# A recurrent mixer with a mixture of experts: a new order for the first group, with shared weight splits and extra matmuls

**Trace summary.** How to read it: one execution, slowest core, us unless ns; L and a number is a source line. 1 busy time by engine, 2 the same in 40 slices (tenths; PEclk the granted TensorE clock), 3 DMA queues, 4 the chain that set the end, 5 groups by cost and what they waited for, 6 DMA issues and landing times.

```text
span 458.2 us, 9042 instructions
## 1 busy us (share of the span) xinstructions
PE 405.0 (88%) x3664; PEld 356.0 (78%) x3664; DVE 347.1 (76%) x638; ACT 215.1 (47%) x369; POOL 136.6 (30%) x139
## 2 busy tenths in 40 slices
PE   0019547999999999999999999999999999999996
PEld 0017436888888889888889888888988898888885
DVE  4888996889966996699858996699669984754332
ACT  6917704592347533582448334652348334433331
POOL 1110302332442234323432234223432333223332
PEclk9999977999999999999999999999999999999999
DMA  8993330000000000000000000000000000000000
GB/s 288 379 379 119 108 106 1 1 1 1 24 1 1 2 24 2 1 1 24 3 0 2 1 24 1 2 0 24 1 2 1 1 24 1 1 1 25 0 2 24
DMA packets 9178, 18.45 MB, mean 40 GB/s; under 512 B 944, under 2 KB 2992, under 8 KB 9136
## 3 DMA queue, kind: packets, MB, share of 16 engines
q1 hardware_dynamic: 8848, 17.83, 11.0%
q10 hardware_dynamic: 288, 0.04, 0.0%
HBM read 15.77 MB, written 2.10 MB: 39 GB/s over the span
## 4 chain that ended last, share of the span: by engine, by line
PE 73%; DVE 19%; issue 3%; ACT 2%; POOL 1%; DMA 1%; POOLq 0%; DVEq 0%
PE ps_u L723 23%; PE ps_g L723 23%; PE ps_acc L738 22%; DVE w_lo L522 2%; DVE act L508 2%; DVE sums L458 2%; DVE ps_u L551 1%; DVE hidden L554 1%; PE ps_b L680 1%; PE ps_b L672 1%; PE ps_kT L662 1%; ACT E L245 1%; DVE sums L448 1%; DVE sums L445 1%; DMA x_nat<-in_x 1%
## 5 line engine op out<-in xcount | busy, mean ns | idle before, releaser
L363 POOL TENSOR_TENSOR h_lo<-hidden,h_hi 128x512 f16<-128x512 f32 x96 | 119.6, 1246 | 287.1 <-ACT h_hi L290 287.0
L290 ACT CAST h_hi<-hidden 128x512 f16<-128x512 f32 x96 | 59.0, 615 | 169.6 <-DVE hidden L554 152.5
L551 DVE TENSOR_TENSOR ps_u<-ps_u,comb_of 128x512 f32<-128x512 f32 x91 | 63.2, 695 | 74.6 <-PE ps_u L723 72.6
L723 PE MATMUL ps_g<-x_hi,w_hi 128*128 128x256 f16 x384 | 105.8, 275 | 6.2 <-DVE w_lo L522 6.2
L738 PE MATMUL ps_acc<-h_hi,w_hi 128*128 128x256 f16 x384 | 105.5, 275 | 2.7 <-POOL h_lo L363 2.7
L723 PE MATMUL ps_g<-x_lo,w_hi 128*128 128x256 f16 x384 | 105.9, 276 | 0.0
L723 PE MATMUL ps_g<-x_hi,w_lo 128*128 128x256 f16 x384 | 105.9, 276 | 0.0
L738 PE MATMUL ps_acc<-h_lo,w_hi 128*128 128x256 f16 x384 | 105.5, 275 | 0.0
L723 PE MATMUL ps_u<-x_hi,w_hi 128*128 128x256 f16 x384 | 105.4, 275 | 0.0
L738 PE MATMUL ps_acc<-h_hi,w_lo 128*128 128x256 f16 x384 | 105.4, 275 | 0.0
L723 PE MATMUL ps_u<-x_lo,w_hi 128*128 128x256 f16 x384 | 105.4, 274 | 0.0
(11 more groups left out here) (96 smaller groups left out, 455.4 us busy)
## 6 DMA issues: line engine op xcount, KB each, us to landing
w_stage<-in_weights SPq DMA_DIRECT2D x24, 384.0 KB, 5.1
out_y<-xT SPq DMA_DIRECT2D x8, 256.0 KB, 2.0
x_nat<-in_x SPq DMA_DIRECT2D x1, 1536.0 KB, 13.8
ctxT<-in_ctx SPq DMA_DIRECT2D x1, 1536.0 KB, 17.4
xT<-in_xt SPq DMA_DIRECT2D x1, 1536.0 KB, 14.6
x_nat<-in_x SPq DMA_DIRECT2D x2, 256.0 KB, 4.5
ctxT<-in_ctx SPq DMA_DIRECT2D x2, 256.0 KB, 6.8
xT<-in_xt SPq DMA_DIRECT2D x2, 256.0 KB, 8.1
```

Of the source, the lines that this page charges most:

```text
L290: nc.scalar.copy(h_hi[:, n % SR, :], hidden[:, n % HR, :]).then_inc(hh_ready, 1)
L363: nc.gpsimd.tensor_tensor(h_lo[:, n % SR, :], hidden[:, n % HR, :], h_hi[:, n % SR, :], ALU.subtract).then_inc(hl_ready, 1)
L551: nc.vector.tensor_tensor(tiles(u), tiles(u), rows_of(n), ALU.mult).then_inc(cu_ready, 1)
L723: last = nc.tensor.matmul(bank[:, n % 2, k * PT:(k + 1) * PT], w[:, at:at + P], xx[:, g % XR, tok], start=(kh == 0 and i == 0), stop=(kh = ...
```

**Old kernel.**

| what | number |
|---|---|
| median of three runs | 460.0 us |
| profiled execution | 459.95 us |
| its span | 458.2 us |
| PE busy | 405.0 us (88%) |
| VectorE busy | 347.1 us (76%) |
| ScalarE busy | 215.1 us (47%) |
| GpSimd busy | 136.6 us (30%) |
| `h_lo` on GpSimd, 128x512 | 96 times, mean 1246 ns |
| `w_stage` loads | 24 of 384 KB |

**Computes.**

```python
B, T, C = 16, 128, 256              # 32 experts, inner size 96, top 8
# x = x + tanh(g_xattn) * wkv(layernorm(x), ctx), per channel over t:
q = max(pp, u + k_t); e1 = exp(pp - q); e2 = exp(u + k_t - q)
y_t = (e1 * aa + e2 * v_t) / (e1 * bb + e2)
q2 = max(pp + w, k_t); e1b = exp(pp + w - q2); e2b = exp(k_t - q2)
aa, bb, pp = e1b * aa + e2b * v_t, e1b * bb + e2b, q2
# x = x + tanh(g_ffn) * moe(layernorm(x)):
probs = softmax(x @ gate_weight.T); topv, topi = top_k(probs, 8)
# weights under TAU are dropped, the rest normalised to c_e
for w_gu, w_d, c_e in experts:       # all 32 experts are computed
    g, u = split(x @ w_gu.T)
    acc = acc + (silu(g) * u) @ w_d.T * c_e
```

**Patch.** Pair 0's relus move from ScalarE to VectorE, and its exponentials are taken in four pieces. Low weight parts are made by GpSimd for 16 tiles and by VectorE for eight (`ON_DVE`); for the former ScalarE also scales the staged tile in place. Units 0 to 4 lose their special form: every unit applies the routing weights to `u`, and the down block of unit n-2 follows the gate-up block of unit n. Pair 1's scans move behind the units. The weight ring has 12 places instead of 10, and fewer loads come ahead of pair 1's inputs. TensorE gets 16 matmuls before, and 6 behind, the transposes of `xn2` of pair 0; nothing reads their results.

```diff
-RING = 10
-HR = 6
+RING = 12
+HR = 3
-EARLY = 5
...
-OFF = dict(stats1=-20, norm1=-19, kT=-17, pp=-17, D=-16, relus=-15, exps=-14, kvev=-13,
-           aa=-12, adds=-11, recip0=-10, recip1=-9, x2=-8, nat=-7, stats2=-6, norm2=-5,
-           xnT=-4, xh=-4, xl=-4, lg=-3, pre=-3, exp_r=-2, post=-2, cT=-1, comb=0)
-TILES_EARLY = 10
-TILES_AT = {0: [10], 1: [11], 2: [12, 13], 3: [14, 15], 4: [16, 17], 5: [18, 19], 6: [20, 21], 7: [22, 23]}
+OFF = dict(stats1=-20, norm1=-19, kT=-17, pp=-17, D=-16, relus=-15, exps=-14, kvev=-12,
+           aa=-11, adds=-10, recip0=-9, recip1=-8, x2=-7, nat=-6, stats2=-6, norm2=-5,
+           xnT=-4, xh=-4, xl=-4, lg=-3, pre=-3, exp_r=-2, post=-2, cT=0, comb=0)
+ON_DVE = (7, 8, 9, 15, 17, 19, 21, 23)
+TILES_EARLY = 11
+TILES_AT = {0: [11], 1: [12], 2: [13], 3: [14], 4: [15, 16], 5: [17, 18], 6: [19], 7: [20, 21], 8: [22, 23]}
...
-            nc.scalar.activation(w_hi[:, wcol(j)], stage, ACT.Copy, scale=WSCALE).then_inc(wh_ready, 1)
+            ins = nc.scalar.activation(w_hi[:, wcol(j)], stage, ACT.Copy, scale=WSCALE)
+            if j not in ON_DVE:
+                ins = nc.scalar.activation(stage, stage, ACT.Copy, scale=WSCALE)
+            ins.then_inc(wh_ready, 1)
...
+        def first_exps(act):
+
+            for k, (i, sign) in enumerate(((1, -1.0), (2, 1.0), (3, 1.0), (0, -1.0))):
+                act.wait_ge(relu0_step, k + 1)
+                nc.scalar.activation(E[:, i, :], E[:, i, :], ACT.Exp, scale=sign).then_inc(e0_step, 1)
...
+        def weight_low(pool, j):
+            pool.wait_ge(wh_ready, j + 1)
+            nc.gpsimd.tensor_tensor(w_lo[:, wcol(j)], w_stage[:, j % RING, :], w_hi[:, wcol(j)],
+                                    ALU.subtract).then_inc(wl_pool, 1)
...
             rs_1(0)
             rs_1(1)
+            for j in range(2):
+                weight_low(pool, j)
+            pool.wait_ge(num_ready, 1)
+            for j in range(2, 4):
+                weight_low(pool, j)
+            pool.wait_ge(x2_ready, 1)
+            weight_low(pool, 4)
             rs_2(0)
+            for j in range(5, TILES_EARLY):
+                if j not in ON_DVE:
+                    weight_low(pool, j)
...
+        def first_relus(dve):
+
+            dve.wait_ge(D_ready, 1)
+            for i, op, col in ((1, ALU.max, 4), (2, ALU.min, 4), (3, ALU.min, 0), (0, ALU.max, 0)):
+                for kh in range(KH):
+                    last = nc.vector.tensor_scalar(halves(E[:, i, :])[:, kh, :], halves(D[:])[:, kh, :],
+                                                   bias[:, col + kh:col + kh + 1], 0.0, ALU.add, op)
+                last.then_inc(relu0_step, 1)
+
+        def first_sums(dve, ch):
+
+            dve.wait_ge(e0_step, 2)
+            nc.vector.tensor_tensor_scan(sums[:, 1:W + 1], E[:, 1, :], E[:, 2, :], 0.0, ALU.mult, ALU.add)
+            dve.wait_ge(e0_step, 3)
+            dve.wait_ge(xt_loaded[0], 32)
+            v = ctxT[:, 0, :].unsqueeze(1).broadcast_to([P, 2, W])
+            nc.vector.tensor_tensor(E[:, 4:6, :], E[:, 2:4, :], v, ALU.mult).then_inc(kvev_ready, 1)
+            dve.wait_ge(e0_step, 4)
...
-            head_stats1(dve, ch, 1)
-            for j in range(3):
-                weight_low_dve(dve, j)
-            head_kvev(dve, 0)
+            first_relus(dve)
+            first_sums(dve, ch)
             head_aa(dve, ch, 0)
...
-            for j in range(3, 6):
-                weight_low_dve(dve, j)
+            for j in range(TILES_EARLY):
+                if j in ON_DVE:
+                    weight_low_dve(dve, j)
             head_xl(dve, 0)
             route_pre(dve, ch, 0)
             route_post(dve, ch, 0)
-            for j in range(6, 8):
-                weight_low_dve(dve, j)
-            unit_prod(dve, 0)
-            unit_prod(dve, 1)
-            head_kvev(dve, 1)
-            for j in range(8, TILES_EARLY):
-                weight_low_dve(dve, j)
-            unit_prod(dve, 2)
-            unit_prod(dve, 3)
-            for n in range(EARLY):
-                if n == EARLY - 1:
-                    unit_prod(dve, n)
-                unit_weigh(dve, n)
             for n in range(NU):
-                if n >= EARLY:
-                    unit_h(dve, n)
+                unit_h(dve, n)
...
+        def keep_clock(count):
+
+            for i in range(count):
+                nc.tensor.matmul(ps_g[:, 0, 0:PT], w_hi[:, 0:P], w_hi[:, PT:2 * PT], start=True, stop=True)
...
             head_nat(pe, 0)
+            wait_tile(pe, 0)
+            keep_clock(16)
             head_xnT(pe, 0)
+            keep_clock(6)
             route_lg(pe, 0)
             for n in range(NU):
                 gate_up(pe, n)
-                if n == 2:
+                if n == 1:
                     route_cT(pe, 0)
+                p = due(n, "cT")
+                if p is not None:
+                    route_cT(pe, p)
...
-                for d in downs_after(n):
-                    down(pe, d)
-                p = due(n, "cT")
-                if p is not None:
-                    route_cT(pe, p)
+                if n >= 2:
+                    down(pe, n - 2)
```

More of the change, by code:

```diff
@@ L60, in due @@
     return None
[L63 to L69, removed]
 class Chain:
@@ L149, in rwkv_moe_kernel @@
         w_loaded = [sem(f"w_loaded{i}") for i in range(RING)]
-        wh_ready, wl_dve = sem("wh_ready"), sem("wl_dve")
+        wh_ready, wl_pool, wl_dve = sem("wh_ready"), sem("wl_pool"), sem("wl_dve")
         pool_const, ident_ready, dec_zero, dec_ready = (sem("pool_const"), sem("ident_ready"), sem("dec_zero"),
@@ L159, in rwkv_moe_kernel @@
         relu_done, E_ready = sem("relu_done"), sem("E_ready")
+        relu0_step, e0_step = sem("relu0_step"), sem("e0_step")
         kvev_ready, den_ready, num_ready, x2_ready = (sem("kvev_ready"), sem("den_ready"), sem("num_ready"),
@@ L168, in rwkv_moe_kernel @@
         g_done, u_done = sem("g_done"), sem("u_done")
-        silu_ready, prod_ready, cu_ready = sem("silu_ready"), sem("prod_ready"), sem("cu_ready")
+        silu_ready, cu_ready = sem("silu_ready"), sem("cu_ready")
         h_ready, hh_ready, hl_ready = sem("h_ready"), sem("hh_ready"), sem("hl_ready")
@@ L173, in rwkv_moe_kernel, with on_dve_before @@
         block = st.enter_context(nc.Block())
+        def on_dve_before(j):
+            return sum(1 for t in ON_DVE if t <= j)
         def wait_tile(eng, j):
-            eng.wait_ge(wl_dve, j + 1)
+            if j in ON_DVE:
+                eng.wait_ge(wl_dve, on_dve_before(j))
+            else:
+                eng.wait_ge(wl_pool, j + 1 - on_dve_before(j))
         def wcol(j):
@@ L198, in x_of @@
                 return x[2 * lo:2 * hi].rearrange("b t c -> t b c")
-            sp.dma_start(x_nat[:, 0:2, :], x_of(0, 1)).then_inc(x_loaded[0], 16)
+            for p in range(2):
+                sp.dma_start(x_nat[:, 2 * p:2 * p + 2, :], x_of(p, p + 1)).then_inc(x_loaded[p], 16)
             for j in range(2):
@@ L203, in _ @@
             sp.dma_start(ctxT[:, 0, :], ctx[0]).then_inc(xt_loaded[0], 16)
-            sp.dma_start(x_nat[:, 2:4, :], x_of(1, 2)).then_inc(x_loaded[1], 16)
-            for j in range(2, 5):
+            for j in range(2, 6):
                 load_weights(sp, j)
             sp.dma_start(xT[:, 0, :], xt[0]).then_inc(xt_loaded[0], 16)
-            for j in range(5, 8):
+            for j in range(6, 11):
                 load_weights(sp, j)
@@ L211, in _ @@
             sp.dma_start(xT[:, 1, :], xt[1]).then_inc(xt_loaded[1], 16)
-            for j in range(8, RING):
+            for j in range(11, RING):
                 load_weights(sp, j)
             sp.dma_start(x_nat[:, 4:B, :], x_of(2, NP)).then_inc(xrest_loaded, 16)
+            for j in range(RING, RING + 4):
+                load_weights(sp, j)
             sp.dma_start(ctxT[:, 2:NP, :], ctx[2:NP].rearrange("n p w -> p n w")).then_inc(xtrest_loaded, 16)
             sp.dma_start(xT[:, 2:NP, :], xt[2:NP].rearrange("n p w -> p n w")).then_inc(xtrest_loaded, 16)
-            for j in range(RING, NJ):
+            for j in range(RING + 4, NJ):
                 load_weights(sp, j)
@@ L249, in head_exps @@
         def head_exps(act, p):
-            act.wait_ge(relu_done, p + 1)
+            act.wait_ge(relu_done, p)
             nc.scalar.activation(E[:, 0:4, :], E[:, 0:4, :], ACT.Exp, scale=-1.0).then_inc(E_ready, 1)
+        def first_exps(act):
+            for k, (i, sign) in enumerate(((1, -1.0), (2, 1.0), (3, 1.0), (0, -1.0))):
+                act.wait_ge(relu0_step, k + 1)
+                nc.scalar.activation(E[:, i, :], E[:, i, :], ACT.Exp, scale=sign).then_inc(e0_step, 1)
         def head_norm2(act, p):
@@ L309, in _ @@
             last.then_inc(dec_ready, 1)
+            head_norm1(act, 0)
             nc.scalar.activation(tg[:, 0:2], par[:, 4:6], ACT.Tanh)
             nc.scalar.activation(gate_hi[:], gate_w[:], ACT.Copy, scale=WSCALE).then_inc(gate_hi_ready, 1)
-            head_norm1(act, 0)
```

(68 more changed lines are left out.)

**Forecast.** The prediction took TensorE, once fed, to bound the kernel, with group 0 where it is not fed. It summed 460.0 - 21.7 (group 0) - 3.5 (routing transposes) + 6 (GpSimd holding up VectorE) to about 441 us, range 435 to 449.

**Outcome.** Faster: a run takes 3.0% less time than it did.

The kernel after takes 446.55 us, median of four runs (445.88 to 447.19), beside 460.06 us before; the ratio is 0.970 with a 95% interval of 0.9679 to 0.9722. That is 13.5 us off, 5.5 us slower than the 441 us that were predicted and inside the range. The profiled execution took 447.19 us with a span of 445.4 us.

The account below looks back on a forecast made before the run.

Parts of the forecast that it names:

- TensorE bounds the kernel once fed, and group 0 is where it is not: Whole kernel: a unit of gate, up and down blocks takes 3 x 1.31 us on TensorE; group 0 leaves it waiting.
- 21.7 us off group 0: Group 0: eight gate-up pairs, five down blocks and pair 1's transposes done at about 63 us instead of 84.72 us.
- should go straight into alternating blocks: Group 0 before unit 5: twelve VectorE calls become three, pair 1's recurrence is spread over units, so PE runs on.
- 4 us of waits for the routing and the first down block before that state: Group 0: some 4 us of waits, added to a start near 31.3 us and 27.5 us of blocks, giving about 63 us.
- slower case: Group 0: stretched VectorE calls hold every unit to 6 us, not 3.9; PE at half rate; 462 us; chance 0.03.
- 3 us off the chain to the first unit, from a pipeline of relus and exponentials: Before the first unit: eight relus of 3.31 us and a 1.92 us exponential become a VectorE-ScalarE pipeline, 3 us off.
- 1 us from transposes and first matmuls at the full rate, by the extra matmuls: Around the first unit: transposes and first matmuls at the full rate take about 1 us more off.
- 3.5 us for the routing transposes: Routing transposes: moving them behind a gate-up block frees most of 4.1 us of waits, 3.5 us in the sum.
- 6 us for GpSimd holding up VectorE: GpSimd makes 16 low parts, an estimated 1.9 us per 768 columns; VectorE's SBUF calls stretch meanwhile; 6 us added.
- the largest term: Group 0: the 21.7 us taken off by reaching the state of 84.72 us at about 63 us.
- the collision: GpSimd's low parts beside VectorE: its calls on SBUF stretch, as w_lo from 0.94 to 1.91 us; charged 6 us.

**Why the prediction was right or wrong.**

**What decides the time.** The main cause of the gain is the order of two transposes in TensorE's list. TensorE works them in turn with its gate, up and down blocks, and a transpose that waits holds all of these up. Moving only these two in the kernel before, the x2 transposes one unit later and the routing transposes behind a gate-up pair, took it from 460.1 to 452.06 us: 8.0 of the 13.5 us. In the kernel after, putting the routing transposes back cost 4.9 us (451.41 us). Most of the rest goes with low weight parts handed to GpSimd inside the units: with these on VectorE the kernel after took 451.09 us, 4.5 us more. That leaves about 1 us (8.0 + 4.5 from 13.5) for the earlier first unit and what was not taken apart. This sum adds gains measured in two different kernels, so an interaction between them is not excluded; how the 8.0 us split between the two transposes was not run either, nor were the relus, the wider ring, the order of loads and the plain form of units 0 to 4 put back by themselves.

**Right: TensorE bounds the kernel once fed, and group 0 is where it is not.** A block keeps its 1.31 us after, and 7.8 us of the gain lie before the transposes of pair 2 at 76.78 us (84.56 before).

**Failed: 21.7 us off group 0.** The state in which eight gate-up pairs, five down blocks and the transposes of pair 1 are done came at 84.72 us before, was forecast for about 63 us, and was reached at 76.8 us, which is 7.8 us earlier than before. The step behind it, that PE "should go straight into alternating blocks" once pair 1's recurrence is spread over the units, named pair 1's transposes but counted PE's blocks alone and left out the wait for what is transposed, pair 1's x2 (TensorE had stood 5.99 us for it before). VectorE makes this x2, and it ended at 69.44 us against 71.34 us before. These two rows give all engines' busy time from the end of `x_lo` to the end of x2, before and then after (window, its length, PE, PEld, DVE, ACT, POOL, clock):

```profile
34.91:71.34 36.43, 22.34 (x170) 17.37 (x170) 35.01 (x58) 16.89 (x28) 5.28 (x4) 0.88 0.31 99
```

```profile
33.38:69.44 36.06, 26.86 (x230) 22.43 (x230) 33.03 (x56) 25.06 (x40) 25.13 (x16) 0.94 0.31 114
```

VectorE needs 36 us for it in both kernels, and is busy for 33 to 35 of them. What changed is that PE works 26.9 us in this stretch instead of 22.3 us. Twelve calls for low parts (11.9 us) became two (3.1 us), 8.8 us less, and nearly all of it was given back: 1.6 us for a sixth unit's products (8.3 instead of 6.7 us), 3.7 us for five calls (two scans, an add, a multiply and a routing call: 10.1 us instead of 6.4 us; the second scan and the add were about as long before), 1.3 us of statistics for pair 2 that now come earlier, and 1.6 us more idle time. Even with GpSimd's low parts inside the units left out, x2 was transposed at 65.75 us, past the 63 us.

**Mis-sized: 4 us of waits for the routing and the first down block before that state.** After, PE idles there 1.3 us for the routing, 0.8 us for a product, 3.2 us for the first `h_lo` and 3.95 us for x2, 9.2 us in all. After the last two stops it runs at half rate: four blocks take 2.64, 1.82, 2.56 and 2.49 us instead of 1.31 us each, 4.3 us more; the granted clock from 69.44 to 76.78 us is 0.59. The prediction had the fall of the clock only in its slower case. A start 2.5 us later than it counted (33.8 instead of 31.3 us), 5.2 us more of waits and 4.3 us at half rate are 12.0 of the 13.8 us between 63 and 76.8 us.

**Mis-sized: 3 us off the chain to the first unit, from a pipeline of relus and exponentials.** It is 1.5 us: `x_lo`, the input of the first blocks, ends at 33.38 us instead of 34.91 us. The first scan does start 3.0 us earlier, at 14.30 us, where it started at 17.30 us before, but 1.2 us of this is the multiply that came ahead of the scan and now follows it. The relus take 3.62 us on VectorE, not less than the 3.31 us on ScalarE. Most of the eight take 340 ns; the longest takes 1781 ns, and GpSimd makes two low parts from 9.07 to 12.31 us. The overlap with the exponentials is what remains of the gain.

**Right in mechanism, without effect: 1 us from transposes and first matmuls at the full rate, by the extra matmuls.** With them the full rate comes at about 34.4 us, without them at about 38.9 us. But the next stop is the routing, so without them the kernel took 446.73 us, a difference of 0.2 us that lies inside the spread.

**Mis-sized: 3.5 us for the routing transposes.** Their place is worth 4.9 us. The wait was read (4.1 us), but not that a pair of transposes takes 0.44 us behind a stop and only 0.22 us within a row of matmuls, which is 1.5 us in seven groups.

**About right: 6 us for GpSimd holding up VectorE.** With GpSimd's low parts inside the units left out the kernel took 441.45 us, 5.1 us less, queueing behind them included; the stretched relu of the first chain is not in this number.

**What the sum owes to luck.** So a loss of 14 us in the largest term (7.8 instead of 21.7 us) met a charge of 6 us that was added on top and in truth lay within that term, and 1.4 us more from the routing: -7.8 - 5.0 gives the 12.8 us of the two traces. The time landed in the range by luck, since these errors went opposite ways.

On the collision, the Trainium skill (SBUF — State Buffer, "Who interferes with whom") says that VectorE and GpSimd share a pair of ports that one instruction holds to its end, and that VectorE calls with two inputs in SBUF, and `tensor_scalar` in its faster modes, can need it. The trace agrees: the scan with two SBUF inputs takes 2.66 us beside a GpSimd low part and 1.22 us without, while the products that read PSUM keep their 0.69 us.

**What to carry to other kernels.**

Where an engine works its list in order, look for the entry that waits for the slowest chain and ask which independent work stands behind it; moving that work ahead pays even when the chain ends no sooner, and putting a consumer into the same step as its producer can make it wait in every round. Before counting a stage by the blocks that the bounding engine has to do, lay down when each input of another engine is ready, for the latest of them sets the end of the stage. Work handed to an engine that hampers the giver saves only part of what it cost: against leaving them out (441.45 us), the low parts inside the units cost 9.6 us when VectorE makes them (451.09 us) and still 5.1 us when GpSimd does (446.55 us).

**What the hardware showed that was not expected.**

- A GpSimd call can hold a VectorE call on SBUF until it is nearly done itself, very small ones included: a routing call on 128x2 elements, 0.22 us before, took 1.46 us and ended at 35.90 us, and GpSimd's three low parts ran from 29.60 to 35.87 us. Not all calls are caught: the reciprocal at 56.54 us kept its 1.75 us beside a low part. It goes the other way too: the low part that started at 43.20 us, just behind a VectorE multiply of two SBUF inputs (43.17 us, 1.22 us), took 2.69 us instead of 1.64 us.
- The price of one offset was larger than its waits. With the x2 transposes in the same unit as x2, PE waited 40.2 us for x2 in all instead of 12.6 us, 22.7 us of it in the six later groups (0.3 us there after), and was busy for 415.2 us instead of 406.8 us with the same matmuls; the kernel took 38 us more than the one after. In the windows at the first of these later waits (4.19 us, to 126.04 us), the rows show a granted clock of 0.61 and 0.54, and blocks take up to 2.56 us instead of 1.31 us.

```profile
124.00:128.00 4.00, 1.96 (x9) 1.60 (x10) 1.95 (x3) 1.60 (x3) 1.35 (x2) 0.61 0.00 0
128.00:132.00 4.00, 4.00 (x22) 2.90 (x20) 0.00 (x0) 0.00 (x0) 0.00 (x0) 0.54 0.02 4
```

The columns are those of the windows above. PE stands still for 4.19 us, its clock falls to the lower of its two levels (1.2 instead of 2.4 GHz), and the first blocks behind the stop run at half rate though nothing is waited for any more.
